# Attention of a fused layer: stages of a block of queries spread over more steps, and the normalisation of the weights moved from VectorE to GpSimd

## The edit

The transposes of a block now stand four steps behind its scores (before two) and the values five (before three), with six buffers of weights for four. ScalarE takes the exponential one step late, and VectorE computes the reciprocal of the sum and the factor of a row two steps late, ahead of the mask of its step. The multiply of the 128x275 weights by that factor moves to GpSimd. GpSimd scales the image in four pieces of 128x256, spread over the steps, each as soon as the two blocks of scores that read the old keys are done. Two one-column operations of VectorE become `tensor_scalar` where they were `scalar_tensor_tensor`, and the two additions to x move to other steps. The diff:

```diff
--- before.py
+++ after.py
@@ -915,7 +915,8 @@
     NK = 2 * Q + NG
     OWN = Q + NG
     V = C + 1
-    LAG_T, LAG_V = 2, 3
+    LAG_E, LAG_N, LAG_T, LAG_V = 1, 2, 4, 5
+    NPR = 6
     with ExitStack() as ctx:
         st = Store(nc, ctx)
         bo = st.sb("bo", [C, 1])
@@ -925,7 +926,7 @@
         qt = [st.sb(f"qt{p}", [C, L]) for p in range(2)]
         vt = [st.sb(f"vt{p}", [Q, NQ, V]) for p in range(2)]
         vg = [st.sb(f"vg{p}", [Q, C]) for p in range(2)]
-        pr = [st.sb(f"pr{i}", [Q, NK]) for i in range(4)]
+        pr = [st.sb(f"pr{i}", [Q, NK]) for i in range(NPR)]
         pt = [st.sb(f"pt{i}", [Q, 3, Q]) for i in range(2)]
         mx, nr, nm, den, rden, rv = (st.sb(n, [Q, 2 * NQ]) for n in ("mx", "nr", "nm", "den", "rden", "rv"))
         ps_p = [st.ps(f"ps_p{i}", [128, 512]) for i in range(2)]
@@ -947,7 +948,8 @@
         nr_ready = st.sem("nr_ready")
         nm_ready = st.sem("nm_ready")
         exp_done = st.sem("exp_done")
-        norm_step = st.sem("norm_step")
+        rden_ready = st.sem("rden_ready")
+        rv_ready = st.sem("rv_ready")
         p_ready = st.sem("p_ready")
         t_done = st.sem("t_done")
         pt_ready = st.sem("pt_ready")
@@ -966,7 +968,7 @@
             def _(sp):
                 for b in range(B):
                     if b >= 2:
-                        sp.wait_ge(x_scaled, b - 1)
+                        sp.wait_ge(x_scaled, 4 * (b - 1))
                     sp.dma_start(r_b[b % 2][:], d["s_ln"][0, b, :].partition_broadcast(C)
                                  ).then_inc(bc_loaded[b % 2], 16)
                 for p in range(2):
@@ -1011,7 +1013,7 @@
                 pe.wait_ge(p_ready, n + 1)
                 if n >= 2:
                     pe.wait_ge(pt_ready, n - 1)
-                w = pr[i % 4]
+                w = pr[n % NPR]
                 out = ps_t[i % 2]
                 if i:
                     nc.tensor.transpose(out[:, 0, :], w[:, 0:Q], ident[:])
@@ -1066,7 +1068,7 @@
                 n = b * NQ + i
                 lo, c = (0 if i else Q), NQ * p + i
                 act.wait_ge(nm_ready, n + 1)
-                nc.scalar.activation(pr[i % 4][:, lo:NK], pr[i % 4][:, lo:NK], ACT.Exp, bias=nm[:, c:c + 1],
+                nc.scalar.activation(pr[n % NPR][:, lo:NK], pr[n % NPR][:, lo:NK], ACT.Exp, bias=nm[:, c:c + 1],
                                      scale=SCALE, accum_out=den[:, c:c + 1]).then_inc(exp_done, 1)
 
             def act_pt(act, b, p, i):
@@ -1089,11 +1091,14 @@
                     for i in range(NQ):
                         if i >= LAG_T or b:
                             act_pt(act, *back(b, p, i, LAG_T))
-                        act_exp(act, b, p, i)
+                        if i >= LAG_E or b:
+                            act_exp(act, *back(b, p, i, LAG_E))
                         if 2 <= i < 4 and b < B - 1:
                             act_proj(act, b + 1, 1 - p, i - 2)
-                for i in range(NQ - LAG_T, NQ):
-                    act_pt(act, B - 1, 1, i)
+                for i in range(LAG_T):
+                    act_pt(act, B - 1, 1, NQ - LAG_T + i)
+                    if i < LAG_E:
+                        act_exp(act, B - 1, 1, NQ - LAG_E + i)
 
 
             def dve_values(dve, b, p, piece):
@@ -1113,31 +1118,29 @@
                 lo, c = (0 if i else Q), NQ * p + i
                 row = vt[p][:, i, C:V]
                 dve.wait_ge(s_done, n + 1)
-                if n >= 4:
-                    dve.wait_ge(t_done, n - 3)
+                if n >= NPR:
+                    dve.wait_ge(t_done, n - NPR + 1)
                 if i == 0:
                     dve.wait_ge(v_evac, 4 * b + 4)
                 apart(dve, waits_apart)
-                nc.vector.tensor_tensor_reduce(pr[i % 4][:, lo:NK], ps_s[i % 2][:, lo:NK], mask[:, i, lo:NK], 1.0,
+                nc.vector.tensor_tensor_reduce(pr[n % NPR][:, lo:NK], ps_s[i % 2][:, lo:NK], mask[:, i, lo:NK], 1.0,
                                                -3.0e38, ALU.add, ALU.max, mx[:, c:c + 1]).then_inc(masked, 1)
                 dve.wait_ge(masked, n + 1)
                 nc.vector.tensor_scalar(nr[:, c:c + 1], mx[:, c:c + 1], row, -SCALE, ALU.add, ALU.mult
                                         ).then_inc(nr_ready, 1)
                 dve.wait_ge(nr_ready, n + 1)
-                nc.vector.scalar_tensor_tensor(nm[:, c:c + 1], row, SCALE, nr[:, c:c + 1], ALU.mult, ALU.add
-                                               ).then_inc(nm_ready, 1)
-
-            def dve_norm(dve, b, p, i):
+                nc.vector.tensor_scalar(nm[:, c:c + 1], row, SCALE, nr[:, c:c + 1], ALU.mult, ALU.add
+                                        ).then_inc(nm_ready, 1)
+
+            def dve_weight(dve, b, p, i):
 
                 n = b * NQ + i
-                lo, c = (0 if i else Q), NQ * p + i
+                c = NQ * p + i
                 dve.wait_ge(exp_done, n + 1)
-                ch = Chain(dve, norm_step, n * 2)
-                ch.step(nc.vector.reciprocal(rden[:, c:c + 1], den[:, c:c + 1]))
-                ch.step(nc.vector.scalar_tensor_tensor(rv[:, c:c + 1], mx[:, c:c + 1], NEG / 2, rden[:, c:c + 1],
-                                                       ALU.is_gt, ALU.mult))
-                nc.vector.tensor_scalar(pr[i % 4][:, lo:NK], pr[i % 4][:, lo:NK], rv[:, c:c + 1], None, ALU.mult
-                                        ).then_inc(p_ready, 1)
+                nc.vector.reciprocal(rden[:, c:c + 1], den[:, c:c + 1]).then_inc(rden_ready, 1)
+                dve.wait_ge(rden_ready, n + 1)
+                nc.vector.tensor_scalar(rv[:, c:c + 1], mx[:, c:c + 1], NEG / 2, rden[:, c:c + 1],
+                                        ALU.is_gt, ALU.mult).then_inc(rv_ready, 1)
 
             def dve_out(dve, b, h):
                 dve.wait_ge(pv_done, b * NQ + 4 * h + 4)
@@ -1155,39 +1158,72 @@
                 for b in range(B):
                     p = b % 2
                     for i in range(NQ):
+                        if i >= LAG_N or b:
+                            dve_weight(dve, *back(b, p, i, LAG_N))
                         dve_mask(dve, b, p, i)
-                        if i >= 1 or b:
-                            dve_norm(dve, *back(b, p, i, 1))
                         if 5 <= i and b < B - 1:
                             dve_values(dve, b + 1, 1 - p, i - 3)
-                        if i == 3 and b:
+                        if i == 1 and b:
+                            dve_out(dve, b - 1, 0)
+                        if i == 5 and b:
                             dve_out(dve, b - 1, 1)
-                        if i == 7:
-                            dve_out(dve, b, 0)
-                dve_norm(dve, B - 1, 1, NQ - 1)
-                dve_out(dve, B - 1, 1)
-
+                for i in range(NQ - LAG_N, NQ):
+                    dve_weight(dve, B - 1, 1, i)
+                for h in range(2):
+                    dve_out(dve, B - 1, h)
+
+
+            def pool_norm(pool, b, p, i):
+                n = b * NQ + i
+                lo, c = (0 if i else Q), NQ * p + i
+                pool.wait_ge(rv_ready, n + 1)
+                nc.gpsimd.tensor_scalar(pr[n % NPR][:, lo:NK], pr[n % NPR][:, lo:NK], rv[:, c:c + 1], None, ALU.mult
+                                        ).then_inc(p_ready, 1)
+
+            def pool_scale(pool, b, p, m):
+
+                if m == 0:
+                    pool.wait_ge(bc_loaded[p], 16 * (b // 2) + 16)
+                if b >= 2:
+                    pool.wait_ge(s_done, NQ * (b - 2) + min(2 * m + 3, NQ))
+                cols = slice(2 * m * Q, 2 * (m + 1) * Q)
+                nc.gpsimd.tensor_tensor(lk[p][:, 2 * m:2 * m + 2, NG:],
+                                        xb(b)[:, cols].rearrange("c (i q) -> c i q", q=Q),
+                                        r_b[p][:, cols].rearrange("c (i q) -> c i q", q=Q), ALU.mult
+                                        ).then_inc(x_scaled, 1)
+
+            def pool_globals(pool, b, p):
+                k = lk[p]
+                pool.wait_ge(x_scaled, 4 * b + 4)
+                apart(pool, waits_apart)
+                nc.gpsimd.tensor_copy(k[:, :, 0:FIRST], k[:, 0:1, NG:NG + FIRST].to_broadcast([C, NQ, FIRST]))
+
+                nc.gpsimd.tensor_copy(k[:, :, FIRST:NG:2],
+                                      k[:, :, NG + STRIDE].unsqueeze(1).to_broadcast([C, NQ, NQ]))
+                nc.gpsimd.tensor_copy(k[:, :, FIRST + 1:NG:2],
+                                      k[:, 1:NQ, NG].unsqueeze(1).to_broadcast([C, NQ, NQ - 1])
+                                      ).then_inc(keys_ready, 1)
 
             @block.gpsimd
             def _(pool):
+                for b in range(2):
+                    for m in range(4):
+                        pool_scale(pool, b, b, m)
+                    pool_globals(pool, b, b)
                 for b in range(B):
                     p = b % 2
-                    k = lk[p]
```

(27 more changed lines are left out.)

## What the kernel has to compute

```python
def _L1_attn_ref(x, Wq, bq, Wk, bk, Wv, bv, Wo, bo, Ws, bs):
    # S = 1024 tokens, D = 128, WINDOW = 128, STRIDE = 64, NUM_GLOBAL = 4
    spike_bool = _spike_indicators(x, Ws, bs)
    mask = ((local | glob | first) & spike_bool[None, :])
    Q = x @ Wq + bq
    K = x @ Wk + bk
    V = x @ Wv + bv
    scores = jnp.einsum('bid,bjd->bij', Q, K) * scale
    scores = jnp.where(mask[None, :, :], scores, -jnp.inf)
    w = jax.nn.softmax(scores, axis=-1)
    w = jnp.nan_to_num(w, nan=0.0)
    out = jnp.einsum('bij,bjd->bid', w, V)
    return out @ Wo + bo
...
t = t + _L1_attn_ref(_ln_t(t), ...)
```

## The kernel as it stood

| | before |
|---|---|
| time, median of 3 | 3126.02 us (3120.11 to 3126.18) |
| the profiled execution | 3129.22 us, span 3126.9 us |
| PE busy | 2828.2 us (90%) |
| DVE busy | 1833.9 us (59%) |
| ACT busy | 1979.8 us (63%) |
| POOL busy | 722.7 us (23%) |
| attention, first to last score multiply (L1007) | 2073.6 to 2674.9 us |

### Profiler output for the unedited kernel

One profiled execution on the slowest core, in us unless ns is written; L12 is line 12 of the kernel. 1 busy time (PEld: TensorE's weight loads), 2 busy tenths in 40 slices (PEclk: granted clock), 3 DMA queues, 4 the chain that ended last, 5 costly groups with the idle time before them and its releaser, 6 DMA issues. The chain is left out here.

```text
span 3126.9 us, 152845 instructions
## 1 busy us (share of the span) xinstructions
PE 2828.2 (90%) x64703; PEld 2537.3 (81%) x64703; DVE 1833.9 (59%) x9811; ACT 1979.8 (63%) x6442; POOL 722.7 (23%) x1225
## 2 busy tenths in 40 slices
PE   0699999999999999999999999958888888899875
PEld 0699999999999999999999999847777777799431
DVE  6555555555555555555555555558777878666214
ACT  3577777777777777777777777625555545566100
POOL 0123222232223222232223322221111111122000
PEclk9999999999999999999999999979999999999667
DMA  6000000000000000000000000011000000001678
GB/s 242 3 5 5 5 5 5 5 5 5 5 5 5 5 5 5 5 5 5 5 5 5 5 5 5 4 42 35 28 28 28 28 28 15 19 39 42 222 255 320
DMA packets 64107, 116.04 MB, mean 37 GB/s; under 512 B 24480, under 2 KB 30176, under 8 KB 63296
## 3 DMA queue, kind: packets, MB, share of 16 engines
q1 hardware_dynamic: 50800, 86.80, 7.8%
q10 hardware_dynamic: 10320, 11.09, 1.2%
q0 software_dynamic: 2304, 8.39, 0.7%
HBM read 79.51 MB, written 26.35 MB: 34 GB/s over the span
## 5 line engine op out<-in xcount | busy, mean ns | idle before, releaser
L574 DVE CUSTOM_DVE_ANT_1 h_parts<-ps_ta,h_parts 128x64 f16<-128x64 f32 x1024 | 230.2, 225 | 659.7 <-ACT ps_ta L494 658.8
L492 ACT ACTIVATE h_parts<-ps_ha,z_undo 128x64 f16<-128x64 f32 x1024 | 319.5, 312 | 316.0 <-PE ps_ha L414 279.9
L414 PE MATMUL ps_ha<-h_parts,w_hi 128*128 128x32 f16 x8192 | 519.4, 177 | 0.1
L414 PE MATMUL ps_ha<-h_parts,w_lo 128*128 128x32 f16 x8192 | 514.7, 176 | 0.0
L414 PE MATMUL ps_hb<-h_parts,w_lo 128*128 128x32 f16 x8192 | 514.7, 176 | 0.0
L414 PE MATMUL ps_hb<-h_parts,w_hi 128*128 128x32 f16 x8192 | 514.5, 176 | 0.0
L414 PEld LDWEIGHTS ps_ha<-h_parts,w_hi 128*128 128x128 f16 x8192 | 394.9, 96 | 62.4 <-issue 52.3
L414 PE MATMUL ps_ha<-h_parts,w_hi_s 128*128 128x32 f16 x8192 | 369.5, 176 | 0.5 <-DVE none L574 0.5
L414 PE MATMUL ps_hb<-h_parts,w_hi_s 128*128 128x32 f16 x8192 | 359.6, 176 | 0.0
L414 PEld LDWEIGHTS ps_ha<-h_parts,w_lo 128*128 128x128 f16 x8192 | 349.6, 96 | 0.0
L414 PEld LDWEIGHTS ps_hb<-h_parts,w_hi 128*128 128x128 f16 x8192 | 349.6, 96 | 0.0
(11 more groups left out here) (275 smaller groups left out, 8046.7 us busy)
## 6 DMA issues: line engine op xcount, KB each, us to landing
w<-in_w SPq DMA_DIRECT2D x32, 1024.0 KB
x_sb<-in_x SPq DMA_DIRECT2D x8, 2048.0 KB, 22.9
r_b<-s_ln SPq DMA_DIRECT2D x32, 512.0 KB, 3.6
out_y<-x_sb SPq DMA_DIRECT2D x32, 512.0 KB, 6.3
s_wn<-wn POOLq DMA_DIRECT2D x16, 512.0 KB, 3.0
wn_c<-s_wn ACTq DMA_DIRECT2D x16, 512.0 KB, 4.7
sm<-rows SPq DMA_DIRECT2D x384, 1.0 KB, 1.9
w_stage<-in_L_conv_w_hh SPq DMA_DIRECT2D x1, 1024.0 KB, 5.4
```

The source lines that it names most:

```text
L414: ins = nc.tensor.matmul(ps_h[half][i][:, p, m % 2, s // 2, :], w[:, k, m * 128:(m + 1) * 128], hx[q][:, k, r, :], start=False, stop=last, ...
L492: nc.scalar.activation(h_hi[p][:, 2 * half:2 * half + 2, s, :], z, ACT.Tanh, scale=z_undo[:, 0:1]).then_inc(hi_ready[half], 1)
L574: nc.vector.tensor_tensor_reduce(h_lo[p][:, 2 * half:2 * half + 2, s, :], h[half][:], h_hi[p][:, 2 * half:2 * half + 2, s, :], H_SCALE, -3 ...
```

## Expected

The prediction saw the attention bound by TensorE's waits for VectorE's normalised weights and its lowered clock. Removing 79 us of waits and 25 us by the clock, less about 10 us given back, makes 94 us less: 3032 us, between 3008 and 3070.

## On the chip

Faster: a run takes 3.4% less time than it did.

| | before | after |
|---|---|---|
| time, median | 3126.1 us (3120.11 to 3131.84) | 3019.67 us (3018.05 to 3022.32) |
| ratio | 1 | 0.9661 (0.9641 to 0.9681) |
| profiled span | 3126.9 us | 3019.2 us |
| first to last score multiply | 601.3 us | 491.8 us |
| POOL busy, whole span | 722.7 us | 970.9 us |

The change made the kernel 106 us faster. All of it lies in the attention: from the first to the last score multiply it is 109.5 us shorter, and behind it nothing changed but the place in time.

A forecast was written before the change was run, and what follows sets the result against it.

The forecast's parts named there:

- 79 us of waits removed: In the attention, TensorE's wait before its transposes for VectorE's normalised weights, 79 us, would go.
- Much of that begins where GpSimd holds a one-column operation: While GpSimd scales an image (2.35 us), a one-column VectorE operation takes 1.57 us; TensorE then waits 2.07 us.
- VectorE loses 92 us of multiplies and 45 of holds: In the attention VectorE loses 256 multiplies of 0.36 us and 32 holds of 1.4 us, leaving about 330 of 595 us.
- At 1.00 without stalls the clock gives 25 us: TensorE's clock in the attention, at 1.00 without stalls, saves at most 6% of 513 us, 31 us; 25 counted.
- Ten us given back for VectorE's wide additions: About 10 us lost to VectorE's two wide additions per image, which GpSimd can still hold, and to a longer tail.
- The estimate of GpSimd's multiply: GpSimd gains 256 multiplies of 275 columns, 0.63 us each at 2.3 ns a column, 161 us in all.
- The rival: GpSimd, busy every step, holds VectorE's operations; VectorE limits the attention at about 640 us, kernel some 3170 us; slower: chance 0.07.

## Afterwards

### Why the prediction was right, and which of its reasons were not

The prediction was 3032 us (3008 to 3070), 94 us less than before; the kernel took 3019.67 us, 106 us less. The direction and the cause of the wait, TensorE standing before its transposes for VectorE's weights, were right. The sum left one term out, and the account of what starts the wait was half right.

**The main cause.** TensorE no longer stands still for weights that come late. Over the attention it idled for 81 us before and for 8 us after, and its busy time fell from 526 to 492 us while its granted clock rose from 0.95 to 1.00. Four kernels that all normalise on VectorE tell what did it. The new order has the transposes four steps behind the scores (before two), the exponential one step late, the factor two steps late and ahead of the mask, and the two additions in other steps. In the kernel before, while GpSimd scales an image, a one-column operation of VectorE takes up to 1.85 us for 0.16; this is called the hold. "Nothing is held" means that the two one-column operations are `tensor_scalar` and the scaling comes in four pieces:

| | GpSimd's scaling holds VectorE | nothing is held |
|---|---|---|
| old order, transposes two steps behind the scores | 3127.9 and 3129.4 us (before) | 3081.8 us |
| new order, transposes four steps behind | 3056.0 us | 3013.2 us |

The order is worth 73 us with the hold and about 68 without; the removal of the hold is worth about 46 us in the old order and 43 in the new. The order is the larger. But both of the first steps bring the clock back, and some 22 us are counted in each for that: with the two operations made `tensor_scalar` alone, TensorE waited nearly as long as before, the clock was 1.00, and its busy time was 504.5 us for 526. With the clock set aside, the order is worth about 51 us with the hold and 68 without, and the removal of the hold about 24 and 43: each is worth more when the other is done.

How the order's share divides between the longer distance, the later normalisation and the moved additions is open: no run puts one of them alone into the old order. The distance is needed, though: the new order with the old distances, the multiplies on VectorE, took 3192.4 us, with 135 us of waits before the transposes. Moving the normalisation to GpSimd, the most visible part of the change, gives some 6 us back: the changed kernel took 3019.7 us, and with the multiply back on VectorE it took 3013.2.

**"79 us of waits removed": right in size.** After the change the transposes wait for nothing, and 7 us wait for the keys instead.

**"Much of that begins where GpSimd holds a one-column operation": half right.** In the kernel before, TensorE's gaps at that place, one step of the eight in each image, sum to some 63 of the 79 us. But with the two operations made `tensor_scalar` alone, the kernel took 3107.9 us and the wait stayed at 76 us: the hold passed on to the 128x275 multiply, which took 1.14 us for 0.36. With the scaling in pieces as well, nothing was held, and 53 us of the wait still stood: some 22 at that place, where a block is normalised only behind the mask of the next, and 29 one step later, behind value copies and an addition. The prediction named the hold as the start of the wait and the distance as a cushion for it; the old order made TensorE wait without any hold.

**"VectorE loses 92 us of multiplies and 45 of holds": too much, and off the path.** Its busy time over the attention fell from 482 to 385 us, by 97 and not by 137, in part because 512 one-column operations take 0.21 us as `tensor_scalar` for 0.16. With the multiplies back on VectorE it was busy for 421 of 455 us, and TensorE idled for 0.5 us. VectorE's busy time was not what bound; its delay was.

**"At 1.00 without stalls the clock gives 25 us": about right, and a term was missing beside it.** The clock is some 22 us, by the run with `tensor_scalar` alone, whose waits sum to as much as before but whose longest is 1.8 us for 2.4. TensorE's busy time fell by 34 us. The other 12 the prediction put at nothing; they went with the waits. At a clock of 1.00 throughout and for the same work, TensorE was busy for 528 us with 163 waits (the new order with the old distances), for 504.5 with 68, and for 485 with 5 (the multiply back on VectorE): an estimate from these is a quarter to a third of a microsecond of busy time for each wait. Why is not shown.

**"Ten us given back for VectorE's wide additions": wrong in kind.** No addition was held: the longest of 64 took 751 ns before and 752 after. What was given back is 7 us for the global keys, behind GpSimd's normalisation. The 12 us between forecast and measurement are in the main the missing term; the smaller errors of the other terms nearly cancel, which is luck.

**The estimate of GpSimd's multiply was too low:** 0.63 us from the scaling's 2.3 ns a column, 0.98 us measured. It does no harm to the transposes, since GpSimd is busy for 342 of 500 us and its result has two steps to spare.

**The rival**, that GpSimd would hold VectorE in every step and the kernel take some 3170 us, did not come: after the change no one-column `tensor_scalar` takes over 217 ns and no addition over 752, though 34 of the additions ran beside GpSimd's normalisation.

### What to carry to other kernels

When an engine that works in order waits for a chain through three others, ask first how many steps lie between its own two instructions of that chain; an order with a longer distance, paid with two buffers more, was worth more here than the removal of the hold, and without the distance the new order was slower than the old. Count also the steps between the last operation of the chain and its reader: making an operation later uses them up. An operation that is held by another engine has a neighbour that can be held next, so look at what follows it before counting on a change of its form. Before moving work to an idle engine, try the new order without the move: a busy engine that has slack may keep up, and the idle one may be needed on time for something else, here the keys. When two changes both bring the clock back, their gains measured one at a time count it twice.

### What the runs showed of the hardware

Which operations of VectorE GpSimd's 128x1024 `tensor_tensor` held: a one-column `scalar_tensor_tensor` with two tensors in SBUF (up to 1.85 us for 0.16), and a 128x275 `tensor_scalar` from SBUF to SBUF (1.14 us for 0.36, begun under the scaling, and 2.54 us, begun 0.01 us earlier by the trace). Not held were one-column `tensor_scalar` (212 to 217 ns throughout). The addition, a `scalar_tensor_tensor` with one tensor in PSUM, never ran under that scaling; with the multiply on VectorE, 29 additions, begun some 0.1 us earlier, ran beside a 128x256 piece for some 0.6 us, and neither was held (741 to 747 ns, and 728 to 738 for the piece). With the pieces it went by which of the two began first: a multiply begun 0.1 us after a 128x256 piece took 0.70 to 0.80 us, and where it began 0.09 to 0.17 us before the piece it took 0.36, and the piece 0.78 to 0.87 us for 0.73. The 0.01 us of the case above is too little to tell. The multiply takes 364 ns for 275 columns and 297 for 147, 0.52 ns a column. The Trainium skill, "SBUF — State Buffer", section "Who interferes with whom", says that VectorE and GpSimd contend for a shared port when the VectorE operation has two inputs in SBUF and GpSimd reads SBUF, or when it runs in a two-port mode, which `tensor_scalar` can enter; these rows agree with both.

The granted clock fell below 1.00 at some of the places where TensorE had stood still for about 2 us. Windows of the kernel before, with a scaling in the first; the last is at another scaling, without a fall:

```profile
2318.00:2322.00 4.00, 1.92 (x12) 1.70 (x12) 3.86 (x11) 1.09 (x3) 2.35 (x4) 0.84 0.30 115
2322.00:2326.00 4.00, 4.00 (x23) 3.29 (x23) 2.67 (x15) 1.98 (x6) 0.00 (x0) 0.73 0.04 16
2326.00:2330.00 4.00, 4.00 (x23) 2.73 (x22) 3.06 (x14) 3.05 (x8) 0.00 (x0) 1.00 0.00 0
...
2338.00:2342.00 4.00, 1.68 (x11) 1.25 (x11) 3.79 (x15) 1.60 (x5) 1.53 (x4) 1.00 0.35 131
```

TensorE is busy for 1.92 of 4 us, the clock falls, and the work behind it pays; at 2338 us it is busy for 1.68 of 4 us and the clock stays at 1.00, there and in the window behind it. By the Trainium skill, "TensorE: Matmul & The Clock Gate", "Part 1: The HAM clock gate", there are only the levels 1.2 and 2.4 GHz; a value such as 0.73 is then a mean over a stretch at both. With the transposes at two steps in the new order, TensorE waited 135 us in pieces of at most 1.3 us and was busy for only 363 of 455 us, and the granted clock was 1.00 all the same:

```profile
2095.00:2550.00 455.00, 362.65 (x2339) 271.01 (x2340) 345.12 (x1350) 198.42 (x567) 77.62 (x151) 1.00 0.07 25
```
